# No norm step at the last chunk of a first down stage, and the last two chunks' moments taken one phase later

**Profile.** How to read it: one execution, slowest core, us unless ns; L and a number is a source line. 1 busy time by engine, 2 the same in 40 slices (tenths; PEclk the granted TensorE clock), 3 DMA queues, 4 the chain that set the end, 5 groups by cost and what they waited for, 6 DMA issues and landing times.

```text
span 4764.7 us, 69433 instructions; the slowest of 8 cores (4715.2 to 4764.7 us)
## 1 busy us (share of the span) xinstructions
PE 4660.4 (98%) x22224; PEld 2134.0 (45%) x22224; DVE 3189.8 (67%) x5346; ACT 977.9 (21%) x1639; POOL 68.7 (1%) x109
## 2 busy tenths in 40 slices
PE   7889999999999999999999999999999999999999
PEld 3334444444444444444444444544444444444444
DVE  3545757767677775776767765677676776667655
ACT  2001133111111104311111111421111111231111
POOL 1000000000000000000000000000000000000000
PEclk9999999999999999999999999999999999999999
DMA  8577454455543431545454343244545443333433
GB/s 129 135 178 224 120 147 149 148 168 165 174 164 121 162 110 58 177 157 177 152 179 156 127 158 93 76 160 155 173 155 173 155 142 136 107 96 141 159 138 131
DMA packets 245903, 694.00 MB, mean 146 GB/s; under 512 B 19504, under 2 KB 113712, under 8 KB 245296
## 3 DMA queue, kind: packets, MB, share of 16 engines
q10 hardware_dynamic: 82944, 469.27, 28.2%
q1 hardware_dynamic: 131744, 133.25, 9.4%
q0 software_dynamic: 30864, 87.04, 9.3%
HBM read 624.47 MB, written 118.49 MB: 156 GB/s over the span
## 4 chain that ended last, share of the span: by engine, by line
PE 93%; DMA 4%; DVE 2%; issue 1%; SPq 0%; ACT 0%; ACTq 0%; DVEq 0%; POOL 0%; POOLq 0%
PE BANK L739 43%; PE BANK L747 27%; PE BANK L700 14%; PE BANK L834 4%; PE BANK L713 4%; DMA xb<-XS 1%; DMA wgu_b<-RNG 1%; DMA RNG<-wgu_b 1%; DMA RNG<-wgu 1%; PE BANK L691 1%; PE BANK L678 1%; DMA XS<-xb 1%; SPq L559 0%; DVE XN L1079 0%; DVE X L1207 0%
## 5 line engine op out<-in xcount | busy, mean ns | idle before, releaser
L739 PE MATMUL BANK<-U,RNG 128*128 128x512 bf16 x6960 | 1631.9, 382 | 0.7 <-ACT SG L919 0.6
L747 PE MATMUL BANK<-HW 128*128 128x512 bf16 x6144 | 1331.3, 379 | 0.0
L739 PEld LDWEIGHTS BANK<-U,RNG 128*128 128x128 bf16 x6960 | 683.1, 98 | 836.2 <-issue 34.1
L747 PEld LDWEIGHTS BANK<-HW 128*128 128x128 bf16 x6144 | 601.2, 98 | 724.9
L739 PE MATMUL BANK<-XN,RNG 128*128 128x512 bf16 x2784 | 721.2, 382 | 40.4 <-DVE U L1156 38.8
L700 PE MATMUL BANK<-XN,RNG 128*128 128x512 bf16 x3072 | 674.1, 379 | 0.0
L1207 DVE SCALAR_TENSOR_TENSOR X<-BANK,X 128x512 bf16<-128x512 f32 x512 | 340.7, 682 | 437.5 <-PE BANK L747 437.1
L912 ACT ACTIVATE U<-BANK 128x512 f32<-128x512 f32 x348 | 207.8, 597 | 1232.9 <-PE BANK L739 1232.2
L700 PEld LDWEIGHTS BANK<-XN,RNG 128*128 128x128 bf16 x3072 | 297.9, 98 | 347.3
L739 PEld LDWEIGHTS BANK<-XN,RNG 128*128 128x128 bf16 x2784 | 272.1, 98 | 378.4 <-issue 63.4
L1163 DVE TENSOR_TENSOR U<-U,BANK 128x512 f32<-128x512 f32 x348 | 239.5, 688 | 290.0 <-PE BANK L739 290.0
(11 more groups left out here) (74 smaller groups left out, 1868.4 us busy)
## 6 DMA issues: line engine op xcount, KB each, us to landing
RNG<-wgu_b ACTq DMA_DIRECT2D x348, 896.0 KB, 4.7
HW<-wd_b ACTq DMA_DIRECT2D x116, 768.0 KB, 11.1
xb<-XS SPq DMA_DIRECT2D x92, 512.0 KB, 3.8
XS<-xb SPq DMA_DIRECT2D x368, 128.0 KB, 4.2
o<-X POOLq DMA_DIRECT2D x15, 2048.0 KB, 11.8
RNG<-wvq_b ACTq DMA_DIRECT2D x56, 512.0 KB, 3.3
wgu_b<-RNG SPq DMA_DIRECT2D x24, 896.0 KB, 8.8
RNG<-wgu POOLq DMA_DIRECT2D x36, 512.0 KB, 10.0
```

Source lines behind the costliest of these rows:

```text
L739: mm = t.matmul(out, w[:, 128 * k:128 * (k + 1)], x, start=(k == 0 and CHAIN[j] == j), stop=(k == 3), skip_group_check=(CHAIN[j] != j))
L747: mm = t.matmul(bank(*group), H[:, T * i + 128 * c:T * i + 128 * (c + 1)], WD[:, D * i + 512 * n:D * i + 512 * (n + 1)], start=(i == 0), s ...
```

**Timings so far.**

- time, median of 3: 4765.64 us (4764.6 to 5234.18)
- profiled execution, its own time: 4766.22 us
- its span (core 5, the slowest): 4764.7 us
- spans of the eight cores: 4715.2 to 4764.7 us
- TensorE busy, core 5: 4660.4 us, 98%
- VectorE busy, core 5: 3189.8 us, 67%
- ScalarE busy, core 5: 977.9 us, 21%
- granted TensorE clock, mean of each core: 0.990 (core 5) to 0.997

**Computes.**

```python
x = x + 0.5 * ffn(layernorm(x))      # ffn: (silu(x Wg) * (x Wu)) Wd, 1024 -> 3072 -> 1024, int weights / 127
x = x + attn(layernorm(x))           # q, v = x Wq, x Wv; state = decaying scan of v over the tokens
                                     # y = layernorm(q * state) * silu(x Wgate); y Wo
x = x + 0.5 * ffn(layernorm(x))
```

**Modification.** The norm step that stood behind the last chunk of the first down stage (hs = 0, c = 7) is left out, and the steps behind it move by one place, so those of k = 0, 2, 3 now end behind chunk 2 of the second down stage. `sum_x` moves from behind chunk 3 to behind chunk 4 of that stage. The moments of the last two chunks of a block (k = 0, 1), which stood inside and behind the last chunk of the second down stage, are taken in the next phase: for block 0 behind chunk 0 of the next phase's first down stage, for block 1 behind the first column of the attention's v and q, and the norm steps that stood there begin one place later. The same arithmetic is done.

```diff
+        def last_moments(s, u):
+            v.wait_ge(ffn_add, ffn_no(4 * s + u, 1, NC - 1, 1, NC))
+            moments(X[u], MV[u], NC - 2, 2)
...
-                    i = NC * hs + c
-                    if k == 0 and s and i < 10:
+                    i = c if hs == 0 else NC - 1 + c
+                    if hs == 0 and c == NC - 1:
+                        pass
+                    elif k == 0 and s and i < 10:
                         first_norm_step(s, 1, i)
-                    elif k == 1 and i < 6:
-                        norm_step(6 * s + 2, 0, i)
+                    elif k == 1 and i == 0:
+                        last_moments(s, 0)
+                    elif k == 1 and i < 7:
+                        norm_step(6 * s + 2, 0, i - 1)
...
-                    if hs and k < 2 and c:
+                    if hs and k < 2 and 0 < c < NC - 1:
                         v.wait_ge(ffn_add, ffn_no(f, 1, c - 1, 1, NC))
                         moments(X[u], MV[u], c - 1, 1)
-                    if hs and c == 3:
+                    if hs and c == 4:
...
-                if k < 2 and hs:
-                    v.wait_ge(ffn_add, ffn_no(f, 1, NC - 1, 1, NC))
-                    moments(X[u], MV[u], NC - 1, 1)
...
-                    if m < 6:
-                        norm_step(6 * s + 3, 1, m)
+                    if m == 0:
+                        last_moments(s, 1)
+                    elif m < 7:
+                        norm_step(6 * s + 3, 1, m - 1)
```

**Outcome.** Run time went down by 0.76%.

The change makes the kernel faster by 0.8%: the ratio is 0.9924 of the kernel before, 95% interval 0.9908 to 0.9941, about 36 us of 4766 us. A second comparison in another job gave 0.992 (0.9905 to 0.9936), 38 us.

A forecast was written before the change was run, and what follows sets the result against it. TensorE, busy 98% of the span, was taken to bound the kernel. Shorter waits for VectorE's first result give 22 + 4 us, less 3 in phase 1: 23 us less, 4765.6 to 4743 us, range 4728 to 4758.

The forecast's parts named there:

- The ten waits behind first down stages: TensorE's waits for E after first down stages of k = 0, 2, 3: 31.4 us together, forecast to lose 22 us.
- The three waits of 1.3 us behind phases k = 0: TensorE's waits for E in later sequences, behind two moments of about 1.5 us each: forecast to go, 4 us in all.
- The sums of x one chunk later: Sums begun at chunk 4 of the second down stage: forecast to end some 7 us before the products want them.
- The clock: TensorE's granted clock: named only as a slower-side risk, denser work granted a lower clock, giving 4775 us; no term in the sum.
- The slowest core, read as slowest by its granted clock: Across cores: the slowest was taken to be slowest by granted clock, 0.990 against 0.997, 50 us of span.
- Phase 1: VectorE's steps there start one chunk, 5.2 us, later, behind an exchange already waited for 3.26 us: forecast 3 us more wait.

**Why the prediction was right on its range and on the mechanism, and where its sum was short.**

The prediction was 23 us less (4743 us, range 4728 to 4758); measured were 36 to 38 us less, some 4728 to 4729 us. The direction and the place held. The range held by luck: 0.9924 of 4765.6 us is 4729.4 us, 1.4 us inside its lower edge, the second comparison's 0.992 is 4727.5 us, just outside it, and a term of some 12 us was missing from the sum. The main cause of the outcome: the change takes VectorE's work out from between the last adds of a down stage and E, the first VectorE result that the next Strassen tile's products wait for, and so shortens TensorE's waits; with the waits go most of the stretches at half clock behind them. The experiment that shows it put three idle statistics operations (2.3 us) back at the ten places of the removed norm step and left all else as changed: the time rose by 34 us, from 0.992 to 0.9991 of the kernel before, and with six operations to 1.0071. It also rules out that the new time of the exchange through DRAM made the gain, since that stayed as changed.

- **The ten waits behind first down stages, forecast 2.2 us less each, 22 us in all, with some 9 us left: right for the waits.** On core 5 the ten fell from 31.3 to 10.2 us, and all waits for E from 38.8 to 11.1 us. Behind five of the ten that were looked at, what remains is a transpose ahead of the last adds that waits 3.4 to 4.3 us for its rows from DRAM. On the cores that are least held up by the first weight loads, less remains (1.1 to 3.4 us).
- **The three waits of 1.3 us behind phases k = 0, forecast 4 us: right.** They are gone, and with the moments moved alone the kernel took 6 us less, interval 0 to 12 us, which doesn't tell 4 from 6 us.
- **The sums of x one chunk later, forecast to end in time: right.** No wait of TensorE for them appears.
- **The clock, left out of the sum: the step that failed.** The prediction took a wait at its own length and named the granted clock only as a way to the slower side, should denser work be granted less. The opposite was measured: the mean granted clock of core 5 rose from 0.990 to 0.996. Many waits of 2 us or more also cost time afterwards: on core 5 the granted clock fell to its lower level (0.50) behind each of the ten, and the next 320 products took 70.7 to 72.1 us where they take 69.23 us with no low stretch. Over the ten places the excess was 2.50 + 2.68 + 1.69 + 1.44 + 2.60 + 1.68 + 2.83 + 1.68 + 1.66 + 1.69 = 20.5 us, and 1.7 us more behind the wait of phase 1; in the changed kernel it is 0.1 us in all. So core 5 gained 27.7 us of waits for E and 22.1 us of clock, less 5.3 us by which its other waits grew (those for loaded weights from 32.0 to 36.8 us): 44.5 us, and its span fell by 45.7 us (4764.7 to 4719.0).
- **Why the metric gained 36 to 38 us and not 46.** The time is that of the slowest core, and that is another one in each execution; core 5 of the traced one had lost more clock than the others. Of the four slowest cores the waits for E fell on average from 37.7 to 12.7 us, the other waits grew by 6.1 us, and the clock lost between the waits (one less the granted clock, summed over the time in which TensorE doesn't wait) fell from 24.8 to 13.0 us: 25.0 - 6.1 + 11.8 = 30.7 us, where their spans fell by 32.1 us. Traced executions are single ones: over all executions of the second comparison these four fell by 38.0 us on average, and the clock lost over their whole spans, waits included, by 13.9 us. The four quick cores lost 25 us of waits for E too, but only some 4 us of clock, as their waits had mostly been 1.5 to 1.9 us long.
- **The slowest core, read as slowest by its granted clock (0.990 against 0.997, 50 us of span): half right.** 0.007 of 4765 us is 33 us and not 50. By the trace core 5 waited 29 us longer than core 2, the quickest, and lost 22 us more clock between its waits.
- **Phase 1, forecast to lose 3 us: wrong.** VectorE's steps did begin later there, by 3.6 us and not by the forecast 5.2 (the first at 415.58 us where it was 412.01), but on core 5 VectorE began E at 446.7 us, 3 us earlier than before, since VectorE stood idle for the exchange for 7.0 us in place of 12.6. Over the eight cores the wait there averaged 2.2 us before and 0.5 us after; in the two kernels with one part each, of which only the one with the moved moments starts the steps later, it was 1.3 and 1.7 us. The steps' later start costs nothing that can be told from the scatter.

The Trainium skill ("TensorE: Matmul & The Clock Gate", Part 1) says that TensorE's clock has two states, 1.2 and 2.4 GHz, that idle time puts it in the lower and activity lifts it again. By its terms a stretch in the lower state costs half its length. The trace agrees where such a stretch stands: in the kernel before, behind the wait at 1156 us on core 5, the granted clock was 0.50 for 4 us and 0.81 for the next 4, which by that reckoning is 2.8 us, and the 320 products took 2.7 us longer.

**What to carry to other kernels.**

Where the engine that bounds a kernel waits at a phase boundary, ask what the helper engine does between its last result of one phase and its first of the next, and put that work where it has idle time: here 36 to 38 us came from moving a few operations, none removed. Price such a wait with what follows it: compare the time of the same block of matmuls behind a wait and without one (70.9 against 69.23 us). TensorE's busy share doesn't show this, since it stood at 98% before and after. Read several cores and all the waits of one kind, not the longest on one core: of waits of 2 us or more, some cost clock and some didn't.

**What the runs showed of the hardware.**

- Waits of 1.3 us left the granted clock of core 5 at 1.00 in the products that followed, while its waits of 2.1 us or more each cost 1.4 to 2.8 us in them. The length of a wait doesn't settle it: on core 5 a wait of 3.09 us cost 2.8 us and one of 3.14 us cost 1.7 us, and on core 3 one of 3.52 us cost nothing. Of the 80 waits behind first down stages before, 50 were of 2 us or more and 34 of these had a stretch at half clock behind them; with six operations put in the 80 were 3.8 to 7.5 us long, and 79 had one. What decides between them was not tried.
- The eight cores of one execution split in two groups that run the same program: before 4746.8 to 4764.7 us (cores 0, 3, 5, 6) and 4715.2 to 4726.3 us, after 4719.0 to 4727.8 us (1, 3, 5, 7) and 4689.9 to 4699.0 us. Before, the slow group waits 25.8 to 30.4 us for the first weights, the quick one 13.0 to 19.5 us. Which cores are slow changes from one execution to the next, but in 54 of the 56 executions that are compared here, of all kernels, the slow group has one core of each pair 0 and 1, 2 and 3, 4 and 5, 6 and 7; why was not tried.
